# First output product, first residual and first context split of the cross attention, moved into the last self-attention turn

**Profiler page.** One profiled execution on the slowest core, in us unless ns is written; L12 is line 12 of the kernel. 1 busy time (PEld: TensorE's weight loads), 2 busy tenths in 40 slices (PEclk: granted clock), 3 DMA queues, 4 the chain that ended last, 5 costly groups with the idle time before them and its releaser, 6 DMA issues.

```text
span 1383.0 us, 28624 instructions
## 1 busy us (share of the span) xinstructions
PE 1272.3 (92%) x9118; PEld 1142.4 (83%) x9118; DVE 1030.7 (75%) x2119; ACT 847.2 (61%) x1941; POOL 518.3 (37%) x553
## 2 busy tenths in 40 slices
PE   4599999999999999999869999999598999999997
PEld 2488888888888888888758888888498999999997
DVE  5387767777877777778758777777656888888878
ACT  2287777777877777778735444445334666666651
POOL 3667666666776566667010100010171000000035
PEclk9799999999999999999989999999699999999999
DMA  7201101110100101001431111110425666677644
GB/s 198 92 1 32 29 31 42 31 37 20 42 27 19 42 31 42 19 28 31 127 96 40 46 44 44 53 32 9 158 105 191 213 218 218 220 220 227 216 142 145
DMA packets 120266, 122.97 MB, mean 89 GB/s; under 512 B 20482, under 2 KB 109078, under 8 KB 120086
## 3 DMA queue, kind: packets, MB, share of 16 engines
q1 hardware_dynamic: 116374, 111.81, 26.3%
q0 software_dynamic: 3840, 10.49, 2.4%
HBM read 93.31 MB, written 28.97 MB: 88 GB/s over the span
## 4 chain that ended last, share of the span: by engine, by line
PE 76%; DVE 8%; ACT 6%; POOL 4%; issue 3%; DMA 2%; SPq 1%; DVEq 0%; ACTq 0%; POOLq 0%
PE acc L1520 11%; PE sc L1506 11%; PE acc L1339 11%; PE acc L1305 8%; PE sc L1320 8%; PE tp L1366 8%; PE acc L1458 4%; PE acc L1487 3%; PE sc L1405 2%; POOL x_sorted L680 2%; PE tp L1467 2%; ACT arena L1105 2%; ACT arena_r L1113 1%; DVE arena_r L762 1%; PE sc L1408 1%
## 5 line engine op out<-in xcount | busy, mean ns | idle before, releaser
L753 DVE TENSOR_REDUCE arena<-sc 128x1 f32<-128x128 f32 (+7 forms) x256 | 192.0, 750 | 77.3 <-PE sc L1323 77.3
L762 DVE TENSOR_TENSOR arena_r<-tp,arena_r 128x512 fp32r<-128x512 f32 (+3 forms) x384 | 201.4, 552 | 41.7 <-ACT arena_r L1113 35.9
L1105 ACT ACTIVATE arena<-sc,arena 128x128 f32<-128x128 f32 (+7 forms) x256 | 190.2, 743 | 22.5 <-DVE arena L753 22.5
L1113 ACT ACTIVATE arena_r<-tp 128x512 fp32r<-128x512 f32 (+3 forms) x384 | 176.5, 492 | 39.0 <-PE tp L1366 33.0
L1221 ACT ACTIVATE arena<-sc,b1T 128x256 f32<-128x256 f32 x248 | 104.0, 471 | 152.5 <-PE sc L1506 139.5
L1320 PE MATMUL sc<-arena_r 128*128 128x512 f32 (+3 forms) x768 | 194.7, 362 | 2.2 <-ACT arena L1105 2.1
L1520 PE MATMUL acc<-arena_r 128*128 128x256 f32 x1488 | 189.5, 288 | 5.3 <-DVE arena_r L992 5.3
L1520 PEld LDWEIGHTS acc<-arena_r 128*128 128x128 f32 x1488 | 184.6, 196 | 5.4 <-issue 5.4
L1366 PE MATMUL tp<-ident,arena 128*128 128x128 f32 x1152 | 176.8, 279 | 12.7 <-DVE arena_r L762 12.7
L1339 PE MATMUL acc<-arena_r 128*128 128x256 f32 (+1 forms) x1280 | 176.2, 284 | 12.2 <-DVE arena_r L762 8.0
L1339 PEld LDWEIGHTS acc<-arena_r 128*128 128x128 f32 x1280 | 161.2, 191 | 16.3 <-DVE arena_r L762 9.3
(11 more groups left out here) (195 smaller groups left out, 2312.3 us busy)
## 6 DMA issues: line engine op xcount, KB each, us to landing
arena<-in_L_ffn_exp_w_dram SPq DMA_DIRECT2D x23, 1024.0 KB, 5.6
arena<-in_L_ffn_exp_w_dram SPq DMA_DIRECT2D x46, 512.0 KB, 3.8
x_sb<-row_inverses SPq DMA_DIRECT2D x32, 256.0 KB, 3.9
attention_out<-x_sb SPq DMA_DIRECT2D x16, 512.0 KB, 2.7
arena<-attention_out SPq DMA_DIRECT2D x16, 512.0 KB, 4.0
x_sorted<-zero_rows SPq DMA_DIRECT2D x46, 128.0 KB, 2.0
arena<-x_sorted SPq DMA_DIRECT2D x23, 256.0 KB, 3.6
y_sorted<-arena SPq DMA_DIRECT2D x23, 256.0 KB, 5.4
```

The lines of the kernel that those rows point to most:

```text
L753: v.tensor_reduce(neg_max[:, s % 2:s % 2 + 1], sc[:, (s % 2) * 1024:(s % 2) * 1024 + n], AX.X, ALU.max, negate=True).then_inc(max_done, 1)
L762: v.tensor_tensor(probT_lo[h][:, t0:t0 + m, at], tp[k][:, 0:m * P].rearrange("p (a b) -> p a b", b=P), probT_hi[h][:, t0:t0 + m, at].bitca ...
L1105: act.activation(prob[s % 2][:, 0:n], sc[:, (s % 2) * 1024:(s % 2) * 1024 + n], ACT.Exp, bias=neg_max[:, s % 2:s % 2 + 1], accum_out=row_s ...
L1113: act.activation(probT_hi[h][:, t0:t0 + m, i % 2 * P:(i % 2 + 1) * P], tp[k][:, 0:m * P].rearrange("p (a b) -> p a b", b=P), ACT.Copy).the ...
```

**Starting point.**

| | us |
|---|---|
| median of three runs | 1386.4 (1384.58 to 1387.6) |
| the profiled execution | 1384.66, its span 1383.0 |
| TensorE busy in the span | 1272.3 (92%) |
| VectorE busy | 1030.7 (75%) |
| ScalarE busy | 847.2 (61%) |
| GpSimd busy | 518.3 (37%) |
| last output of the last turn taken by VectorE | 693.28 |
| first output product of the cross stage, TensorE | 693.67 to 697.36 |
| first energies of the cross stage | 706.79 |

**Reference program.**

```python
x = x + attn(layernorm(x))           # causal, 16 heads of 64, output product Wo (1024 x 256) + bo
x = x + xattn(ctx, ctx, layernorm(x), mask)   # 16 heads of 16 over 154 keys, masked, @ W_out.T + b_out
x = x + ffn(layernorm(x))            # shared FFN plus the top 2 of 8 experts
```

```python
scores = jnp.einsum('bhsd,bhtd->bhst', q, k) / jnp.sqrt(jnp.float32(DH))
attn = jax.nn.softmax(jnp.where(causal[None, None, :, :], scores, -jnp.inf), axis=-1)
out = jnp.einsum('bhst,bhtd->bhsd', attn, v)
out = out.transpose(0, 2, 1, 3).reshape(x.shape[0], seq_len, NUM_HEADS * DH)
return out @ Wo + bo
...
energy = jnp.einsum('nqhd,nkhd->nhqk', q, k)        # q: layernorm of x + the line above; k: the context
energy = jnp.where(mask == 0, jnp.float32(-1e+20), energy)
```

**Change tried.**

- TensorE's output product of tile 0 is issued in the last turn behind the transposes of step 13.
- The high and low parts of the first batch's context are made in the last turn, one of four in each of steps 2, 5, 8 and 11 (ScalarE the high, VectorE the low). The parts of the two batches get buffers of their own, and the first batch's lies over the score operands of batch 0, which the last turn (batch 1) doesn't read.
- VectorE computes the first tile's residual between the taking of the last two outputs of self-attention.
- GpSimd computes the first tile's inverse deviation and sets the zeros ahead of the last turn's multiply (`scale_turn`), not behind it.
- The cross pipeline starts at tile -1 instead of -2.

```diff
-        q_parts = [[region_r(S) for _ in range(2)] for _ in range(2)]
-        k_hi = [[region_r(S) for _ in range(2)] for _ in range(2)]
-        k_lo = [[region_r(S) for _ in range(2)] for _ in range(2)]
+        score_parts = [[[region_r(S) for _ in range(2)] for _ in range(3)] for _ in range(NB)]
+        q_parts, k_hi, k_lo = [[of_batch[i] for of_batch in score_parts] for i in range(3)]
...
-        ctx_hi, ctx_lo = region_r(NB, NQ, UH, K2), region_r(NB, NQ, UH, K2)
+        ctx_hi, ctx_lo = [None] * NB, [None] * NB
+        for b in range(NB):
+            ctx_hi[b], ctx_lo[b] = region_r(NQ, UH, K2), region_r(NQ, UH, K2)
+            assert b > 0 or place_r[0] <= scores_at + 6 * S
...
+        CONTEXT_AT = {2 + 3 * h: h for h in range(UH)}
+        FIRST_Y_AT = 13
...
-            peeled(-2, 2)
+            peeled(-1, 2)
...
+            def inverse_deviation_2(tile):
+
+                pool.wait_ge(var2_done, tile.t + 1)
+                pool.tensor_tensor(ln2_r, ln2_var, power[:, 0:1], ALU.pow).then_inc(rstd2_done, 1)
             attention(turn, pool.Fori)
-            scale_turn(TURNS - 1, 1)
-
-            pool.wait_ge(lo_ready, TURNS * QK)
-            pool.wait_ge(o_taken, TURNS * PV_UNITS + FREE)
+            inverse_deviation_2(Tile(None, 0))
             for u in range(2):
                 step(pool.memset(pr[u], 0.0))
             pool.sem_inc(zeros_ready, 1)
+            scale_turn(TURNS - 1, 1)
...
                     low_probabilities(it, s)
                     if next_turn and s in SLOT_OF:
                         value_parts(it + 1, 1 - b, SLOT_OF[s])
+                    if not next_turn and s in CONTEXT_AT:
+                        context_low(0, CONTEXT_AT[s])
...
+            def context_low(b, h):
+                v.wait_ge(ctx_hi_ready, b * UH + h + 1)
+                v.scalar_tensor_tensor(ctx_lo[b][:, :, h, :], ctxT[:, b, :, :], in_head[:, h:h + 1],
+                                       ctx_hi[b][:, :, h, :].bitcast(F32), ALU.mult, ALU.subtract).then_inc(ctx_ready, 1)
...
-            attention(turn, counted_loop)
-            invert_sums(TURNS - 1, 1)
-            for n in UNIT_BEHIND.values():
-                take_output(TURNS - 1, 1, n)
...
+            def first_residual(tile, between):
+
+                v.wait_ge(y_done, tile.t + 1)
+                after(v, xn2_turned, tile.t)
+                if tile.j is None and tile.n % TB == 0:
+                    v.wait_ge(x_again[tile.n // TB], 16)
+                residual(tile.t, acc[1][:, 0:D], bo_b[:], y_taken, xn2, ln2_sum, ln_sq, ln2_var, between=between
+                         ).then_inc(var2_done, 1)
...
+            attention(turn, counted_loop)
+            invert_sums(TURNS - 1, 1)
+            take_output(TURNS - 1, 1, UNIT_BEHIND[0])
             v.wait_ge(rows_in, 64)
+            first_residual(Tile(None, 0), None)
+            take_output(TURNS - 1, 1, UNIT_BEHIND[1])
             tiles(cycle, counted_tiles)
...
+            def context_high(b, h):
+                act.activation(ctx_hi[b][:, :, h, :], ctxT[:, b, :, :], ACT.Copy, scale=in_head[:, h:h + 1]
+                               ).then_inc(ctx_hi_ready, 1)
...
+                    if not next_turn and s in CONTEXT_AT:
+                        if s == min(CONTEXT_AT):
+                            act.wait_ge(lo_ready, TURNS * QK)
+                        context_high(0, CONTEXT_AT[s])
...
+                    if not next_turn and s == FIRST_Y_AT:
+                        pe.wait_ge(w_in, 32)
+                        outputs_product(Tile(None, 0))
+
+            def outputs_product(tile):
+
+                pe.wait_ge(o_staged[tile.odd], tile.half * 16 + 16)
+                for r in range(J):
+                    mm = pe.matmul(acc[1][:, 0:D], oT[tile.odd][:, r, :], wo_sb[:, r, :], start=(r == 0), stop=(r == J - 1))
+                mm.then_inc(y_done, 1)
```

More of the change, by code:

```diff
@@ L667, in cycle @@
                 if ahead.real:
-                    pool.wait_ge(var2_done, ahead.t + 1)
-                    pool.tensor_tensor(ln2_r, ln2_var, power[:, 0:1], ALU.pow).then_inc(rstd2_done, 1)
+                    inverse_deviation_2(ahead)
                 if last.real:
@@ L854, in shift @@
                 i.then_inc(shifted_done, 1)
[L856 to L860, removed]
             def cycle(tile, b, b_next):
@@ L864, in cycle @@
                 for q in range(NQ):
-                    if q == 3 and tile.j is None and tile.n in (-2, 0):
-                        context_low((tile.n + 2) // 2)
+                    if q == 3 and tile.j is None and tile.n == 0:
+                        for h in range(UH):
+                            context_low(1, h)
                     of_unit = tile if q < 2 else near
@@ L902, in cycle @@
                         if ahead.real:
[L903 to L908, removed]
+                            first_residual(ahead, (lambda: cross_output(tile)) if tile.real else None)
                         elif tile.real:
@@ L1163, in cross_exp @@
                 act.activation(pr[u][:, :, 0:KR], energy[u][:, :, P:K2], ACT.Exp, scale=CD ** -0.5).then_inc(cexp_done, 1)
[L1165 to L1168, removed]
             def cycle(tile, b, b_next):
@@ L1173, in cycle @@
                 for q in range(NQ):
-                    if q == 3 and tile.j is None and tile.n in (-2, 0):
-                        context_high((tile.n + 2) // 2)
+                    if q == 3 and tile.j is None and tile.n == 0:
+                        for h in range(UH):
+                            context_high(1, h)
                     if tile.real:
@@ L1392, in _ @@
             pe.wait_ge(ctxT_copied, 3)
-            pe.wait_ge(w_in, 32)
             pe.wait_ge(rest_in, 16 * UH * NB)
@@ L1405, in energies @@
                         pe.matmul(bank, xn2_parts[tile.odd][:, q // 2, q % 2, :],
-                                  keys[:, b, q, 2 * a:2 * a + 2, :].rearrange("p h k -> p (h k)"),
+                                  keys[b][:, q, 2 * a:2 * a + 2, :].rearrange("p h k -> p (h k)"),
                                   start=(part == 0), stop=False)
@@ L1451, in besides @@
                     if ahead.real:
-                        pe.wait_ge(o_staged[ahead.odd], ahead.half * 16 + 16)
                         if last.real:
@@ L1456, in besides @@
                             pe.wait_ge(y_taken, near.t + 1)
-                        for r in range(J):
-                            mm = pe.matmul(acc[1][:, 0:D], oT[ahead.odd][:, r, :], wo_sb[:, r, :], start=(r == 0), stop=(r == J - 1))
-                        mm.then_inc(y_done, 1)
+                        outputs_product(ahead)
             def cycle(tile, b, b_next):
```

**Forecast.** The prediction took a chain of waits, not an engine, to bound the seam after attention: 9.9 − 2.3 − 4 = 3.6 us, plus 1.6 us from the clock, about 5 us together, giving 1381.2 us, range 1376.5 to 1385.2 us.

**Outcome.** About level: a run takes 0.19% less time than it did.

The changed kernel took 1382.74 us (median of 12 runs, 1381.69 to 1384.78), the kernel before 1385.62 us beside it (12 runs, 1384.33 to 1387.6): a ratio of 0.9981 with a 95% interval of 0.9972 to 0.999, or 2.9 us less. The profiled execution took 1382.1 us, its span is 1380.0 us.

A forecast was written before the change was run, and what follows sets the result against it.

The forecast's parts named there:

- a gain of about 5 us: Whole kernel: 3.6 us from seam, product and split, plus 1.6 us from the clock, passed on by the cross stage.
- The outcome held likeliest: Whole kernel: faster by over 0.2%, chance 0.70; within 0.2% had 0.23, slower 0.07.
- The range: Whole kernel: predicted time between 1376.5 and 1385.2 us, around 1381.2 us.
- the seam would lose 9.9 us: Between last attention turn and cross tiles: about 3.2 us remain in place of 13.1 us, so 9.9 us go.
- The 13.1 us that were to go: Seam before the change: from TensorE's first output product at 693.67 us to the first cross energies at 706.79 us.
- the 3.2 us that were to stay: Seam after the change: mask, scaling, transposes and split from the last output's taking, estimated at about 3.2 us.
- the output product in the turn would be exposed for 2.3 of its 3.7 us: Last turn: the product adds 3.69 us where TensorE is busy 7.14 of 10 us; 2.3 us taken as exposed.
- the split would cost 4 us, between 2.5 and 6: Last turn: ScalarE's 2.89 us and VectorE's 3.17 us, with VectorE waiting for each high part, cost 4 us.
- a shorter pause at the seam might keep TensorE's clock up, worth 1.6 us: Seam: granted clock was 0.50 from 700 to 710 us; a shorter pause may avoid it, worth 0 to 3 us.
- the later store might hold up the third tile's attention rows: Cross stage, in the case for the other side (1389.2 us): rows loading behind the later last store arrive 3 us late.

**Why the prediction was right in its direction and too high in its gain.**

1381.2 us was forecast, from a gain of about 5 us; measured were 1382.74 us and a gain of 2.9 us (ratio 0.9981, 0.9972 to 0.999). The outcome held likeliest, faster by over 0.2%, was missed by a hair, 0.19%. The range held the time, helped a little by the start of the count: it was 1386.4 us from three runs, where twelve gave 1385.62 us.

The main cause of the outcome: a gain of 10.7 us at the seam, from the last value product to the first energies of the cross stage (16.49 to 5.83 us), most of which the last attention turn gave back by becoming 8.7 us longer. Of these, 6.6 us are the split of the first batch's context into high and low parts: with the split alone put back behind the turn, the stretch of the turn up to the value product of step 13 measured 23.75 us, against 23.76 us before the change and 30.35 us with it. At the seam the split in the turn saved 1.9 us (7.71 us with it put back), so moving it cost more than it brought; with it put back the kernel took 1378.44 us (ratio 0.9951, 0.9935 to 0.9967).

- That GpSimd's inverse deviation stood behind a multiply that waits for a DMA, and that with the product and the residual moved the seam would lose 9.9 us: right, 10.66 us. The 13.1 us that were to go began at the output product and the 3.2 us that were to stay at the last output's taking; both counted from the end of that taking, it is 13.50 us before and 2.84 after. The order of GpSimd's queue is one part of it: moving that alone, with nothing put into the turn, measured 3.28 us at the seam and a ratio of 0.9974 (0.9964 to 0.9984), as much as the whole change can claim. The Trainium skill ("PSUM — Partial Sum Buffer", section "Engine vs sequencer instructions") has ScalarE, VectorE and GpSimd as strict first-in, first-out queues; the trace agrees, with the inverse at 703.36 us behind the multiply of 700.13 to 702.51 us before, and with 3.81 us of VectorE's waits in the turn after.
- That the output product in the turn would be exposed for 2.3 of its 3.7 us: right, 2.12 us (2.82 us with the split put back behind the turn).
- That the split would cost 4 us, between 2.5 and 6: this is the term that was mis-sized. It cost 6.59 us. The mechanism named, VectorE standing in its queue for ScalarE, is there: without the waits the stretch up to the value product of step 13 was 2.30 of the 6.59 us shorter. That isn't the waits' exact share, as the run without them met a collision of its own. In pieces: the high parts alone in the turn cost 1.16 us; low parts that are made one step later, with no wait in front, bring it to 4.29 us; making them in the same step, with 3.81 us of waits, to 6.59 us. So 1.16 us is the price of the high parts and 3.13 us that of low parts without waits; 1.71 of these 3.13 us lie in a stretch where one low part met GpSimd's multiply. The last 2.30 us come of making the low parts a step earlier, which brings the waits and also puts the fourth of them ahead of the value product of step 13. The forecast had reckoned with slack in a turn where VectorE was busy 13.55 of 15 us, and there was little for it.
- That a shorter pause at the seam might keep TensorE's clock up, worth 1.6 us: nearly right in size, 1.34 us, but the clock wasn't kept up; it fell later, at the end of the energies, and was 0.50 from 706 to 708 us instead of from 700 to 712 us. What wasn't foreseen is a fall inside the turn: behind a stretch in which TensorE was busy 0.50 of 2 us, it ran at half the clock from 672 to 675 us. From the value product of step 8 (671.18 us) to that of step 9 (675.03 us) it took 3.85 us, as against 2.28 us before. No low part was made in between and TensorE was busy throughout, so the 1.57 us are put down to the clock; that is an inference, as no run kept the waits at the full clock. As an estimate, without them the split would have cost 6.59 − 1.57 = 5.0 us, inside the bounds that were given. Making the low parts a step later gave back nothing of the 1.57 us: its 2.30 us were saved ahead of the two products (1.79) and behind them (0.65), while between them it took 3.99 us, at the full clock but with a low part that met GpSimd's multiply.
- That the later store might hold up the third tile's attention rows: it didn't. The third tile's output product, which reads them, starts 66.3 us behind the last value product left over from the turn before (722.71 − 656.45), and in the kernel before 69.6 us (726.46 − 656.91): it starts 3.29 us earlier, as much as the second tile's product ends earlier.

The sum by measured terms is 10.66 − 6.59 − 2.12 + 1.34 = 3.29 us, beside 2.9 us by the medians.

**What to carry to other kernels.**

Before moving work into a stage that seems to have room, look at whether its engines hand each other the tiles in a chain: work on an engine that is 90% busy there can cost most of its time (three low parts, one of them stretched by GpSimd, kept VectorE busy for 4.15 us and lengthened the turn by 3.13 us), and a producer and its consumer put into the same step make the consumer's engine wait as well; a step between them made the turn 2.3 us shorter. The same low parts that cost 5.4 us in the turn, the dip of the clock included, cost 1.7 us at the seam, where VectorE had a wait to fill. And look for the cheap part of a large move: the reordering of one queue alone was worth as much as the whole change.

**What was not expected of the hardware.**

VectorE and GpSimd stood in each other's way. In the changed kernel with VectorE's low parts of the context made one step later than ScalarE's high parts, one of them began while GpSimd's multiply was running and took 2.45 us in place of 0.85. GpSimd's and VectorE's timelines of that kernel:

```profile
666.46 2.38 POOL L639 TENSOR_TENSOR x_sb<-x_sb 128x1024 f32<-128x1024 f32 x1 [18.16 <-DMA x_sb<-row_inverses]
```

```profile
667.04 2.45 DVE L817 SCALAR_TENSOR_TENSOR arena_r<-context,in_head,arena_r 128x616 fp32r<-128x616 f32 x1
669.42 0.81 DVE L758 TENSOR_REDUCE arena<-sc 128x1 f32<-128x640 f32 x1
```

The low part ends at 669.49 us, 0.65 us behind the multiply's end at 668.84 us: it looks as if it had stood until about then. In the changed kernel the low part came first (667.77 us) and the multiply, begun at 667.86 us, was the one that grew:

```profile
667.86 2.99 POOL L639 TENSOR_TENSOR x_sb<-x_sb 128x1024 f32<-128x1024 f32 x1 [18.25 <-DMA x_sb<-row_inverses]
```

Here 2.99 us, there 2.38, which is also its length in the kernel before (2.39). VectorE's operations that read scores or transposes from the accumulation memory ran beside the multiply at their usual length (0.82 us for a maximum over 640 columns at 668.55 us). The Trainium skill ("SBUF — State Buffer", section "Who interferes with whom") calls the port pair that VectorE shares with GpSimd an exclusive lock, has a VectorE instruction with two SBUF inputs contend with a GpSimd instruction that reads SBUF, and lets the issue order decide which of them blocks. Both traces agree: the one that began second grew, the low part by 1.60 us and the multiply by 0.61 us. In the kernel with the later low parts, TensorE's stretch between the value products of steps 8 and 9 took 672.07 − 668.08 = 3.99 us, 1.71 over the 2.28 us of before. The low part's own 0.85 us is in it as well, so how much of the 1.71 us is the collision's wasn't separated.
